# A mixture-of-experts kernel: the last expert's matmuls back to the tokens, regrouped and moved ahead of a branch

**Trace summary.** The page is one execution under the profiler, slowest core; times in us unless marked ns, Lnnn a source line. Parts: engine busy times, 40 slices in busy tenths (PEclk is TensorE's granted clock), DMA queues, the critical chain, the costliest instruction groups (busy, mean ns, idle before and its releaser), DMA issues.

```text
span 355.2 us, 11802 instructions
## 1 busy us (share of the span) xinstructions
PE 314.6 (89%) x4992; PEld 264.7 (75%) x5006; DVE 186.2 (52%) x614; ACT 160.3 (45%) x420; POOL 201.5 (57%) x169
## 2 busy tenths in 40 slices
PE   4999899999986899999997899578889599999885
PEld 3887687777766899999986587456668398887772
DVE  1741124344327556566667610767867744556564
ACT  1133313233223445444445035898782346566540
POOL 0010694544444999999976289002134599998251
PEclk9999999999999999999999589999896879999996
DMA  7999993000081479978753890000010139932132
GB/s 264 430 396 432 419 419 149 31 3 4 31 330 56 150 292 373 370 288 285 265 188 110 321 388 2 3 4 4 2 34 32 46 99 320 325 133 57 49 98 94
DMA packets 15895, 64.77 MB, mean 182 GB/s; under 512 B 2912, under 2 KB 8160, under 8 KB 11104
## 3 DMA queue, kind: packets, MB, share of 16 engines
q1 hardware_dynamic: 14304, 59.79, 44.7%
q0 software_dynamic: 1536, 4.20, 3.8%
HBM read 54.60 MB, written 9.37 MB: 180 GB/s over the span
## 4 chain that ended last, share of the span: by engine, by line
PE 64%; DVE 14%; ACT 9%; issue 6%; POOL 3%; DMA 3%; SPq 0%; DVEq 0%; ACTq 0%; POOLq 0%
PE ps L956 9%; PE ps L570 8%; PE ps L958 8%; PE ps L957 8%; PE ps L577 4%; PE ps L1709 3%; DVE area_a L1577 3%; PE ps L629 3%; PE ps L1357 3%; DVE hid L1057 3%; DVE hid L1052 2%; PE ps L606 2%; ACT area_a L1554 2%; ACT ps L1023 2%; POOL area_q L1215 2%
## 5 line engine op out<-in xcount | busy, mean ns | idle before, releaser
L1215 POOL TENSOR_TENSOR wslot<-wslot 128x1024 bf16<-128x1024 f32 x48 | 89.3, 1898 | 17.6 <-DMA wslot<-blob_dram 14.3
L956 PE MATMUL ps<-xeT,wslot 128*128 128x0 bf16 (+1 forms) x224 | 41.2, 227 | 4.1 <-DVE xeT L1046 3.5
L957 PE MATMUL ps<-xeT,wslot 128*128 128x0 bf16 (+1 forms) x224 | 41.1, 227 | 0.0
L958 PE MATMUL ps<-xeT,wslot 128*128 128x0 bf16 (+1 forms) x224 | 41.1, 227 | 0.0
L1215 POOL TENSOR_TENSOR area_w<-area_w 128x1024 bf16<-128x1024 f32 x20 | 37.2, 1898 | 0.0
L1080 DVE TENSOR_TENSOR ps<-act_g,ps 128x160 f32<-128x160 f32 x64 | 21.0, 328 | 25.9 <-ACT act_g L1013 23.8
L1577 DVE SCALAR_TENSOR_TENSOR area_a<-area_a,ps 128x512 f32<-128x512 f32 x32 | 20.5, 683 | 26.5 <-ACT area_a L1554 26.4
L570 PE MATMUL ps<-area_y,area_w 128*128 128x128 f32 x256 | 32.3, 281 | 1.9 <-ACT area_a L657 0.6
L278 POOL TENSOR_TENSOR rstd<-var,root 128x1 f32<-128x1 f32 x10 | 6.1, 608 | 48.9 <-DVE var L270 29.3
L570 PEld LDWEIGHTS ps<-area_y,area_w 128*128 128x128 f32 x256 | 29.7, 192 | 4.0 <-ACT area_a L657 1.4
L956 PE MATMUL ps<-hid,wslot 128*128 128x0 bf16 (+1 forms) x160 | 28.7, 222 | 2.5 <-DVE hid L1052 2.2
(11 more groups left out here) (227 smaller groups left out, 877.6 us busy)
## 6 DMA issues: line engine op xcount, KB each, us to landing
wslot<-blob_dram SPq DMA_DIRECT2D x16, 1024.0 KB, 6.8
wslot<-blob_dram SPq DMA_DIRECT2D x4, 2048.0 KB, 12.5
area_w<-blob_dram SPq DMA_DIRECT2D x6, 1024.0 KB, 10.3
slots_dram<-hid SPq DMA_DIRECT2D x8, 544.0 KB, 11.0
area_q<-blob_dram SPq DMA_DIRECT2D x2, 2048.0 KB, 19.0
area_w<-blob_dram SPq DMA_DIRECT2D x2, 2048.0 KB, 7.9
area_q<-blob_dram SPq DMA_DIRECT2D x2, 1024.0 KB, 19.8
xe<-slots_dram SPq DMA_DIRECT2D x14, 128.0 KB, 2.1
```

Of the source, the lines that this page charges most:

```text
L956: nc.tensor.matmul(out, high, x_high, start=first, stop=False)
L957: nc.tensor.matmul(out, high, x_low, start=False, stop=False)
L958: return nc.tensor.matmul(out, low, x_high, start=False, stop=last)
L1215: return nc.gpsimd.tensor_tensor(w_low[L][s][:, at], w_at[L][s][:, at], w_high[L][s][:, at], ALU.subtract)
```

**Old kernel.**

- time, median of 3 runs: 358.85 us (357.5 to 362.56)
- the profiled execution: its time, its span: 356.86 us, 355.2 us
- busy share of the span: TensorE, weight loads, VectorE, ScalarE, GpSimd: 89%, 75%, 52%, 45%, 57%
- share of the chain that ended last: TensorE, VectorE, ScalarE, issue, GpSimd, DMA: 64%, 14%, 9%, 6%, 3%, 3%
- L833 matmuls of both layers: 16, 282/284/393 ns (min, median, max)
- granted TensorE clock, 347.7 to 350.2 us and 350.2 to 355.2 us: 0.90 and 0.50 of full

**Reference program.**

```python
h = tok(x, tok_weight)                                  # 512 x 256
h = h + attn0(layernorm(h), Wq, Wk, Wv, Wo)             # causal softmax, 16 tokens per image
h = h + moe0(layernorm(h), gate, w1, w2, w3)            # top 2 of 8 experts
h = h + attn1(layernorm(h), wq, wk, wv, wo, rf)         # linear attention on sin/cos features
h = h + moe1(layernorm(h), Wg, alpha, ln_w, ln_b, fc1_w, fc1_b, fc2_w, fc2_b)
return h

# moe, for each token
val, idx = top_k(logits, 2); g = softmax(val)
out = sum over the two chosen e of g[e] * expert_e(x)
```

**Change tried.** The 16 matmuls are put into four runs of four, each of one weight form: high part with `back`, high part with `back_more`, low part with `back`, low part with `back_more`. Each run waits for its own quarter of the data: ScalarE signals after each of its two copies, VectorE after each of its two subtractions (new semaphore `back_low`). All four tiles get their last matmul in the fourth run. The call goes ahead of the branch in both layers. The results lie in other places of PSUM (upper halves of banks 7 and 5, banks 1 and 2), and so that they stay clear, the branch's body uses banks 3 and 4 alone for its inner blocks.

```diff
-        hot_ready, back_full = sem("hot_ready"), sem("back_full")
+        hot_ready, back_full, back_low = sem("hot_ready"), sem("back_full"), sem("back_low")
...
-        LAST_BANK = (3, 5, 1, 2)
+        LAST_AT = [ps[:, bank, at:at + D] for bank, at in ((7, D), (5, D), (1, 0), (2, 0))]
...
         def last_back_pe(pe, m):
-            for part in range(2):
-                pe.wait_ge(m.z_taken, E + 1 + part)
-                for t in range(NT):
-                    out, at = ps[:, LAST_BANK[t], 0:D], slice(t * P, (t + 1) * P)
-                    nc.tensor.matmul(out, back[:, at], y_parts[:, part, 0, :], start=(part == 0), stop=False)
-                    mm = nc.tensor.matmul(out, back_more[0:CT, at], y_parts[0:CT, part, 1, :], start=False, stop=(part == 1))
-                    if part == 1:
-                        mm.then_inc(back_full, 1)
+            columns = [slice(t * P, (t + 1) * P) for t in range(NT)]
+            pe.wait_ge(m.z_taken, E + 1)
+            for t in range(NT):
+                nc.tensor.matmul(LAST_AT[t], back[:, columns[t]], y_parts[:, 0, 0, :], start=True, stop=False)
+            pe.wait_ge(m.z_taken, E + 2)
+            for t in range(NT):
+                nc.tensor.matmul(LAST_AT[t], back_more[0:CT, columns[t]], y_parts[0:CT, 0, 1, :], start=False, stop=False)
+            pe.wait_ge(back_low, 2 * m.layer + 1)
+            for t in range(NT):
+                nc.tensor.matmul(LAST_AT[t], back[:, columns[t]], y_parts[:, 1, 0, :], start=False, stop=False)
+            pe.wait_ge(back_low, 2 * m.layer + 2)
+            for t in range(NT):
+                nc.tensor.matmul(LAST_AT[t], back_more[0:CT, columns[t]], y_parts[0:CT, 1, 1, :], start=False,
+                                 stop=True).then_inc(back_full, 1)
...
         def layers_pe(pe, m, n, s, w):
...
-                pe.wait_ge(hidden, KF * n + f + 1)
+                pe.wait_ge(hidden, KF * n + f + 3)
...
-                        mm = nc.tensor.matmul(ps[:, 1 + f % 4, j * R:(j + 1) * R], w[:, o:o + P], xeT[:, s, k, 0:R],
+                        mm = nc.tensor.matmul(ps[:, 3 + f % 2, j * R:(j + 1) * R], w[:, o:o + P], xeT[:, s, k, 0:R],
...
         def last_high_act(act, m):
             act.wait_ge(m.z_full, E)
-            nc.scalar.copy(y_parts[:, 0, 0, :], ps[:, 6, 0:D])
+            nc.scalar.copy(y_parts[:, 0, 0, :], ps[:, 6, 0:D]).then_inc(m.z_taken, 1)
             nc.scalar.copy(y_parts[0:CT, 0, 1, :], ps[0:CT, 6, D:2 * D]).then_inc(m.z_taken, 1)
         def last_low_dve(dve, m):
-            dve.wait_ge(m.z_taken, E + 1)
-            nc.vector.tensor_tensor(y_parts[:, 1, 0, :], ps[:, 6, 0:D], y_parts[:, 0, 0, :], ALU.subtract)
+            dve.wait_ge(m.z_taken, E + 2)
+            nc.vector.tensor_tensor(y_parts[:, 1, 0, :], ps[:, 6, 0:D], y_parts[:, 0, 0, :],
+                                    ALU.subtract).then_inc(back_low, 1)
             nc.vector.tensor_tensor(y_parts[0:CT, 1, 1, :], ps[0:CT, 6, D:2 * D], y_parts[0:CT, 0, 1, :],
-                                    ALU.subtract).then_inc(m.z_taken, 1)
+                                    ALU.subtract).then_inc(back_low, 1)
...
             rows_out_pe(pe, m, E - 1)
+            last_back_pe(pe, m)
             with pe.If(more):
...
                 pe.wait_ge(o.z_taken, E * OVER + 1)
-            if L == 1:
-                last_back_pe(pe, m)
...
         def project1_pe(pe):
-            last_back_pe(pe, main[0])
             pe.wait_ge(w1_ld, 16)
```

More of the change, by code:

```diff
@@ L740, in gathered_dve @@
             st.step(add_gathered(t, 1))
-        LAST_BANK = (3, 5, 1, 2)
+        LAST_AT = [ps[:, bank, at:at + D] for bank, at in ((7, D), (5, D), (1, 0), (2, 0))]
         def last_back_dve(dve, st, layer, t, done=None):
             dve.wait_ge(back_full, layer * NT + t + 1)
-            ins = nc.vector.scalar_tensor_tensor(h[:, t, :], ps[:, LAST_BANK[t], 0:D], g_last[:, t:t + 1], xn[:, t, :],
+            ins = nc.vector.scalar_tensor_tensor(h[:, t, :], LAST_AT[t], g_last[:, t:t + 1], xn[:, t, :],
                                                  ALU.mult, ALU.add)
@@ L879, in expert_act @@
                 if L == 0:
-                    nc.scalar.activation(act_g[:, f % 4, 0:R], ps[:, 1 + f % 4, 0:R], ACT.Silu).then_inc(m.g_ready, 1)
+                    nc.scalar.activation(act_g[:, f % 4, 0:R], ps[:, 3 + f % 2, 0:R], ACT.Silu).then_inc(m.g_ready, 1)
                 else:
-                    nc.scalar.activation(hid[:, f, 0:R], ps[:, 1 + f % 4, 0:R], ACT.Gelu_apprx_tanh,
+                    nc.scalar.activation(hid[:, f, 0:R], ps[:, 3 + f % 2, 0:R], ACT.Gelu_apprx_tanh,
                                          bias=w[:, V_B1 + f:V_B1 + f + 1]).then_inc(m.g_ready, 1)
@@ L913, in hidden_dve @@
                 dve.wait_ge(m.g_ready, KF * n + f + 1)
-                nc.vector.tensor_tensor(hid[:, f, 0:R], act_g[:, f % 4, 0:R], ps[:, 1 + f % 4, R:2 * R],
+                nc.vector.tensor_tensor(hid[:, f, 0:R], act_g[:, f % 4, 0:R], ps[:, 3 + f % 2, R:2 * R],
                                         ALU.mult).then_inc(m.hid_ready, 1)
```

**Forecast.** VectorE's idle times before TensorE's first tile bound the gain, then its own additions set the pace: 1.8 us in layer 0 plus 0.7 us in layer 1 make 2.5 us, giving 356.2 us, between 353.8 and 358.4.

**After the run.** Run time went down by 0.8%.

With the change the kernel takes 354.34 us (median of 21 runs, 352.53 to 356.45), against 357.75 us of the kernel before (median of 21 runs, 354.27 to 365.62). The ratio is 0.992 with a 95% interval of 0.9895 to 0.9946: a small gain, clear of the noise, of 1.9 to 3.8 us, 2.9 us in the middle (1 less the ratio, times 357.75). The profiled execution after has a time of 353.08 us and a span of 351.3 us; the one before had 356.86 and 355.2.

What follows compares the result with a forecast made beforehand.

Steps and rivals of the forecast that it cites:

- the 0.7% that the prediction says: Whole kernel: the summed gain of 2.5 us as a share of its time, with the spread of the runs about that size.
- The bound: Both layers: VectorE's idle time until TensorE's first finished tile, 1.80 us in layer 0 and 0.71 us in layer 1.
- The late start in layer 0: Layer 0: most of TensorE's 1.71 us idle is passing the branch; ahead of it the first run begins 1.2 us earlier.
- every 0.11 to 0.13 us once of one form: Matmuls of 256 columns: pitch within one form, estimated from 0.05 us at about 100 columns.
- The 0.25 us each of before: Layer 0 before: ten matmuls of two alternating forms, VectorE coming 2.51 us after their start.
- the thirteen matmuls: Layer 0: matmuls now needed for the first tile, 1.7 us at most, the tile there near 195.0 when VectorE comes free.
- The rival in which the branch, now passed later, runs into the weight loads: Layer 0: passing the branch takes four times its 1.7 us, transposes 2.6 us late, some 360.7 us; no separate chance given.
- The smaller rival: Matmuls keep 0.25 us each: first tile some 0.5 us earlier in layer 0, none in layer 1, near 358.3 us; no chance given.

**Why the prediction was right.**

The forecast was 356.2 us, 2.65 us below the 358.85 us of before that was known then; the sum behind it, 1.8 us in layer 0 and 0.7 us in layer 1, gives 2.5 us. Measured were 354.34 us against 357.75 us, a ratio of 0.992 (0.9895 to 0.9946), or 2.9 us with 1.9 to 3.8. The forecast time is 1.86 us high, 1.1 us of it because the median of the first three times of the kernel before lay above that of 21. Those three, 357.5 to 362.56 us, spread by 1.4%, twice the 0.7% that the prediction says. The main cause is that VectorE no longer stands idle before it adds the last expert's results: 1.80 us in layer 0 and 0.71 us at the end of layer 1 were idle time released by TensorE, and both are gone. From ScalarE's first copy to the transposes that follow in layer 0 the time fell from 6.85 to 5.11 us, and from the copy to the first addition in layer 1 from 3.10 to 2.43 us. That is 2.41 us by the rows.

- The bound was read from the right place: the idle time of the engine that sets the pace, not TensorE's busy time. The forecast of 1.8 and 0.7 us was taken from those two brackets; 1.74 and 0.67 us were measured. After the change VectorE is last, with nothing left to gain from TensorE's side: in layer 1 of a kernel where TensorE's first tile was done 0.4 us before VectorE came free (the old order with the 32-row matmuls padded to 128 rows), the addition came at 2.42 us, here at 2.43.
- The late start in layer 0 was read as TensorE passing the branch, although the profile's bracket named VectorE's subtraction as the releaser. With the call alone put back behind the branch, the first matmul came 1.67 us after the copy's start again, instead of 0.43, and the profile called the idle time "issue". So the reading holds, for 1.24 us of 1.67; 1.2 us had been forecast. In layer 1 the branch of that layer delayed nothing (0.42 us with the call ahead of it, 0.43 behind it). The Trainium skill's page "Runtime: NRT & Kernel Launch", section "Instruction fetch mechanics", says that a taken branch to a target outside the loaded window waits for a fetch; the delay in layer 0 agrees in kind, but no run here shows a fetch as its cause.
- The matmuls were to follow each other every 0.11 to 0.13 us once of one form. Within a run it is 0.11 us: (0.61 - 0.27) / 3, with 0.27 us for a single one. The estimate was scaled from 0.05 us "at about 100 columns", and the row gives no column count (128x0), so that number was assumed. The 0.25 us each of before was a quotient: the trace has 0.21 us at full clock, and the rest is the end of the tenth matmul and the clock's fall to half near 196.1 us, inside the ten. The step left out of the estimate is the change of form between two runs, another 0.1 us three times: from the first run's start to the fourth's it is 1.62 us, so the thirteen matmuls took 1.89 us, where 1.7 us "at most" had been said. That it cost nothing is luck: the first tile was ready just as VectorE came free, and in the kernel whose TensorE waits for both copies and for both subtractions, 0.25 us later, the addition came 0.25 us later too.
- That the form is the reason was assumed, and it held: with the 32-row matmuls padded to 128 rows in the old order the pitch fell from 0.21 to 0.11 us at full clock, and layer 1 gained the same 0.68 us. The page "TensorEngine Tiling (Array Packing)" of the Trainium skill, section "Key Properties", has it that changing the tiling mode drains TensorE, and gives no time for it; the 0.1 us at each change between 128 and 32 rows agrees with that, if a plain 32-row weight counts as a mode of its own, which no run here shows.
- The rival in which the branch, now passed later, runs into the weight loads did not come about. TensorE left the matmuls near 195.1 us and had 2.45 us until the transposes in which to pass the branch; the wait that ended last there was VectorE's norm, and from the first addition to the transposes it took 2.67 us, as before. The window from 195 to 197 us had a DMA share of 0.26. That the 2.45 us are always enough isn't shown: with padded matmuls and the call behind the branch, passing it left TensorE idle for 3.50 us. The smaller rival, in which the matmuls stay at 0.25 us each, was put at 0.5 us of gain in layer 0 and none in layer 1, with thirteen matmuls to the first tile; it falls by the 0.11 us measured within a run.
- How the 2.41 us divide: in layer 0 the place alone brings 1.19 us (0.99 by the earlier start, 0.20 as the clock no longer falls inside the ten matmuls), the four runs 0.30 us more and the two finer signals 0.25 us (first addition at 4.18, 2.99, 2.69 and 2.44 us after the copy: before, the old order ahead of the branch, four runs with coarse signals, the change). With the call alone put back the place was worth 1.28 us there. In layer 1 the place brings nothing; runs and signals bring 0.67 us, some 0.11 us of it again the clock, which before fell inside the ten matmuls there too (2.42 us from the first matmul to the addition, 2.31 us where all ten ran at full clock).

The difference of 3.9 us between the two profiled spans is larger than 2.41 us. 1.24 us of it lie in code that was not touched, 145.05 to 147.56 us long in six profiled executions without an order by the change; 0.56 of them arise in its first 10 us, where full clock came back 6.8 us behind the start of the transposes before and 5.7 us after. What the change gives beyond 2.4 us, if anything, is not settled, and the interval of the times allows for nothing. The kernels with the call put back behind the branch (1.0028 of before, 0.9973 to 1.0083) and with the two forms in turn (0.9995, 0.994 to 1.0049) show no gain by time, where the rows of the trace give them 1.1 and 1.0 us; the padded kernel and the one with coarse signals were timed once each. What these four say rests on the local rows of one trace each.

**What to carry to other kernels.**

Where TensorE takes turns between weights of 128 and of 32 rows, sort the matmuls by form: each change cost 0.1 us here, as much as a matmul of 256 columns took. Padding the small weights to the large form did the same in layer 1, in the old order and without the finer signals (first addition at 2.42 us). Work that must follow closely on the last results belongs ahead of a branch, so that passing the branch falls into a later wait. And size a gain by the idle time of the engine that waits, since that is all there is to win there.

**What was not expected of the hardware.**

Passing a branch without entering it had no fixed price: it kept TensorE idle for 1.71 us in layer 0 of the kernel before and of the one with the call put back, 3.50 us at the same place in the kernel with padded matmuls, and nothing beyond the wait for ScalarE at the branch of layer 1, whose body is a shorter one. (Of each idle time some 0.47 us are the wait for ScalarE.) In the 3.50 us packets of both instruction queues were seen, the last of them in the window of 197.4 to 198.4 us, below (the DMA view of that kernel: queue, packets, MB, share); in the two stretches of 1.71 us there was none. But packets of both also fell between 346.40 and 347.75 us of the kernel before, around the branch of layer 1, one of them inside TensorE's idle time, and there nothing was delayed. So what sets the price stays open; neither a wait for these packets nor the length of the body was tried.

```profile
q14 instruction: 1, 0.01, 2.5%
```

After these 3.50 us of idle time the granted clock was at half while the 16 matmuls ran, so the delay cost twice: they went at a pitch of 0.21 us in place of 0.11. The fall itself came no earlier for the longer idle time: 3.46 us after ScalarE's copy begins here, 3.43 and 3.41 us after it in the two kernels with 1.71 us of idle time. Here the late matmuls all lie behind it. The windows of that kernel (us; busy PE, PEld, DVE, ACT, POOL; PEclk; DMA share; GB/s):

```profile
195.50:198.94 3.44, 0.00 (x0) 0.00 (x0) 1.74 (x5) 1.89 (x3) 2.05 (x2) 1.00 0.37 106
198.94:202.10 3.16, 3.15 (x15) 2.26 (x16) 0.70 (x2) 0.00 (x0) 0.00 (x0) 0.50 0.48 118
```
